# Graph network of four layers: seven columns by TensorE in layers two to four, and a new order of loads, transposes and stores

### What is the reference?

```python
x = _layernorm(x + _L0_gnn_ref(x, edge_attr_64, ...))   # 2-head attention with edge features, softmax over a target's edges
x = _layernorm(x + _L1_gnn_ref(x, edge_attr_3, ...))    # sum of 4 Gaussian-weighted copies of h[src], then + feat + bias
x = _layernorm(x + _L2_gnn_ref(x, deg_isqrt[:, None], src, dst, 3125))   # maximum of f[src] * norm[src] * norm[dst]
x = _layernorm(x + _L3_gnn_ref(x, edge_index, ...))     # 1-head attention with self loops
```

### What was edited?

C goes from 5, 6, 7, 6 to 5, 7, 7, 7 columns (the first half of seven is four columns, the second three), so that GP is 13, 11, 11, 11. SyncE loads the quotients of a group ahead of the row store in all layers (before: in layer one alone). Layer two takes the fetch order of the others (fill three groups ahead, comparisons four), three fills stand ahead of its loop instead of two, and the copy of its last row into `row_tail` goes: the next group reads it in its row buffer. TensorE's fetch has its halves apart; in layer one the transposes of the next group stand between them. In the last five groups of layers two to four a table (`LATE`) moves the fills of the last two or three groups to later groups. x is stored in four pieces, each as soon as it is ready (layer one's last multiplication is cut into four for it).

```diff
@@ -45,7 +45,8 @@
 CORRW = [132, 64, 64, 66]
 CH = [65, 64, 64, 65]
 CHUNKS = [(0, 6), (6, 13), (13, 19), (19, 25)]
-C = [5, 6, 7, 6]
+STORES = 16 * len(CHUNKS)
+C = [5, 7, 7, 7]
 CM = max(C)
 GP = [G - c for c in C]
 PARTS = [[(0, (c + 1) // 2), ((c + 1) // 2, c)] for c in C]
@@ -54,7 +55,8 @@
 HR = 3
 FILL0 = 8
 SOFT = (0, 3)
-BANK0 = [(0, 3), (0, 4), (0, 4), (0, 3)]
+BANK0 = [(0, 3), (0, 4), (0, 4), (0, 4)]
+LATE = [{}, {40: None, 41: 43, 42: 44}, {40: None, 41: 43, 42: None, 43: 44}, {40: None, 41: 43, 42: 44}]
 ROW_SLOT = [[0, 1, 2, 0, 1], [0, 1, 2, 0, 1], [0, 1, 2, 3, 4], [0, 1, 2, 3, 4]]
 READ0 = 4
 TURN0 = 3
...
@@ -467,22 +467,18 @@
                 with nc.sync.Fori(1, IT) as it:
                     for s in range(U):
                         load_indices(l, it * U + s, s)
-                        if l == 0:
-                            load_srow(l, it * U + s, s)
+                        load_srow(l, it * U + s, s)
                         store_rows(l, it * U + (s - U), s)
-                        if l > 0:
-                            load_srow(l, it * U + s, s)
                 for s in range(U):
                     store_rows(l, NG - U + s, s)
-                if l < 3:
-                    sp.wait_ge(x_ready, l + 1)
-                    sp.dma_start(x_tab[l + 1].rearrange("(p k) f -> p k f", k=NK),
-                                 (xt if l == 1 else xs)[:, :, :]).then_inc(x_stored, 16)
-            sp.wait_ge(x_ready, 4)
-            sp.dma_start(out.rearrange("(p k) f -> p k f", k=NK), xs[:, :, :]).then_inc(out_stored, 16)
-            sp.wait_ge(out_stored, 16)
-
-            sp.wait_ge(x_stored, 48)
+                for c, (b0, b1) in enumerate(CHUNKS):
+                    sp.wait_ge(x_ready, l * len(CHUNKS) + c + 1)
...
@@ -607,6 +603,7 @@
 
                 before, of = SLOT_BEFORE[l][s]
                 act.wait_ge(row_stored[l][of], it * 16 + 16 * (before + 2))
+                act.wait_ge(row_read[l], it * U + (s + READ0 + 2 + U * before + of - s))
 
             def weigh_rows(l, it, s):
 
@@ -616,9 +613,7 @@
                 act.wait_ge(logits_ready[l], g + 1)
                 nc.scalar.activation(wexp[:, s, :, 0:heads, :], wexp_in[:, s, :, 0:heads, :],
                                      ACT.Exp).then_inc(w_ready[l], 1)
-                before, of = SLOT_BEFORE[l][s]
                 wait_slot(l, it, s)
-                act.wait_ge(row_read[l], g + (READ0 + 2 + U * before + of - s))
                 act.wait_ge(w_ready[l], g + 1)
                 by_head = rows.rearrange("p j (h c) -> p h j c", h=heads)
                 nc.scalar.copy(by_head[:, :, :, D:D + 1],
...
@@ -776,33 +771,42 @@
                 stride = ROWW[l] // units
                 pe.wait_ge(split_ready[l], 1)
 
-                def fetch(it, s):
+                def fetch(it, s, q):
                     g = it * U + s
                     if isinstance(g, int) and g >= NG:
                         return
-                    pe.wait_ge(hot_ready[l], g + 1)
-                    for q, (c0, c1) in enumerate(PARTS[l]):
-                        pe.wait_ge(filled[l], fills(g - 1, q))
-                        for c in range(c0, c1):
-                            for a in range(NT):
-                                for t in range(3):
-                                    last = nc.tensor.matmul(
-                                        ps[:, BANK0[l][q] + c - c0, 0:NB * D], hot(l, s)[:, a, c * P:(c + 1) * P],
-                                        split(l)[:, t, a * NB:(a + 1) * NB, :].rearrange("p b f -> p (b f)"),
-                                        start=(a == 0 and t == 0), stop=(a == NT - 1 and t == 2))
-                        last.then_inc(fetched[l][q], 1)
-
-                def turn_and_dot(it, s):
+                    if q == 0:
...
+                        turn(*later(it, s, 1))
+                        fetch(*later(it, s, 2), 1)
+                        dots(*later(it, s, 1))
+
+                    for n in range(2):
+                        fetch(0, n, 0)
+                        fetch(0, n, 1)
+                    turn(0, 0)
+                    dots(0, 0)
                     with nc.tensor.Fori(0, IT - 1) as it:
                         for s in range(U):
-                            turn_and_dot(it, s)
-                            fetch(*later(it, s, 2))
+                            round_of(it, s)
                     for s in range(U):
-                        turn_and_dot(IT - 1, s)
-                        fetch(*later(IT - 1, s, 2))
+                        round_of(IT - 1, s)
                 else:
                     with nc.tensor.Fori(0, IT) as it:
                         for s in range(U):
-                            fetch(it, s)
...
@@ -1153,15 +1164,16 @@
 
                 g = it * U + s
                 it4, s4 = later(it, s, 4)
-                s3 = (s + 3) % U
-                fills_three = not isinstance(g, int) or g + 3 < NG
+                g3 = LATE[l].get(g, g + 3) if isinstance(g, int) else g + 3
+                s3 = (s + 3) % U if not isinstance(g, int) or g3 is None else g3 % U
+                fills_three = not isinstance(g, int) or g3 is not None and g3 < NG
                 hot_four = not isinstance(g, int) or g + 4 < NG
                 picked = None
 
                 if hot_four:
                     wait_hot(l, it4, s4)
                 if fills_three:
-                    wait_fill(l, g + 3, 0)
+                    wait_fill(l, g3, 0)
 
                 def at(j):
 
@@ -1173,7 +1185,7 @@
                     q, b = (0, j // 2) if j < 2 * NB else (1, j - 2 * NB)
                     if fills_three and b < NB and (q or j % 2 == 0):
                         if b == 0 and q:
-                            wait_fill(l, g + 3, 1)
+                            wait_fill(l, g3, 1)
                         elif b:
                             step.need(picked)
                             v.nop(nofuse=True)
...
@@ -1303,43 +1315,25 @@
             def sum_rows(it, s):
 
                 g = it * U + s
-                fills_two = not isinstance(g, int) or g + 2 < NG
-                hot_three = not isinstance(g, int) or g + 3 < NG
-                s2, s3 = (s + 2) % U, (s + 3) % U
-                rows = row_slot(1, s)
-                if hot_three:
-                    wait_hot(1, it + (s + 3) // U, s3)
+                rows, back = row_slot(1, s), row_slot(1, (s - 1) % U)
+                fetch_at = fetch_steps(1, it, s)
                 dve.wait_ge(mult_ready[1], g + 1)
                 v.sem_inc(slot_free[1], 1)
-                if fills_two:
-                    wait_fill(1, g + 2, 0)
-                summed = picked = None
+                summed = None
                 for j in range(G):
                     if j == 0:
                         dve.wait_ge(scanned[1], g + 1)
                     else:
                         step.need(summed)
-                    ins = v.scalar_tensor_tensor(rows[:, j, :], row_tail if j == 0 else rows[:, j - 1, :],
+                    if j == 1:
+                        v.sem_inc(row_read[1], 1)
+                    ins = v.scalar_tensor_tensor(rows[:, j, :], back[:, G - 1, :] if j == 0 else rows[:, j - 1, :],
                                                  keep[:, bass.ds(g * G + j, 1)], rows[:, j, :], ALU.mult, ALU.add)
-                    summed = step.mark(ins)
-                    if j < 2 * NT and j % 2 and hot_three:
-                        ins = hot_tile(1, s3, j // 2)
-                        if j // 2 == NT - 1:
-                            ins.then_inc(hot_ready[1], 1)
-                    q, b = (0, j // 2) if j < 2 * NB else (1, j - 2 * NB)
-                    if fills_two and b < NB and (q or j % 2 == 0):
-                        if b == 0 and q:
-                            wait_fill(1, g + 2, 1)
-                        elif b:
-                            step.need(picked)
-                            v.nop(nofuse=True)
-                        ins = pick(1, s2, q, b)
-                        if b < NB - 1:
-                            picked = step.mark(ins)
-                        else:
-                            ins.then_inc(filled[1], 1)
-                step.need(summed)
-                v.tensor_copy(row_tail, rows[:, G - 1, :]).then_inc(scanned[1], 1)
+                    if j < G - 1:
+                        summed = step.mark(ins)
+                    else:
+                        ins.then_inc(scanned[1], 1)
+                    fetch_at(j)
 
             def loop_rows():
 
@@ -1347,13 +1341,9 @@
                     sum_rows(it, s)
                     multiply_first(it, s + 1)
 
-                for n in range(3):
-                    make_hot(1, n)
-                for n in range(2):
-                    fill(1, n, n, 0)
-                    fill(1, n, n, 1)
+                first_fills(1, 3)
                 multiply_first(0, 0)
-                run_groups(group, G + 2 * (NB - 1) + 2)
```

(97 more changed lines are left out.)

### What does the profiler show before the change?

How to read it: one execution, slowest core, us unless ns; L and a number is a source line. 1 busy time by engine, 2 the same in 40 slices (tenths; PEclk the granted TensorE clock), 3 DMA queues, 4 the chain that set the end, 5 groups by cost and what they waited for, 6 DMA issues and landing times.

```text
span 3478.4 us, 68494 instructions
## 1 busy us (share of the span) xinstructions
PE 2659.6 (76%) x18026; PEld 1908.9 (55%) x18026; DVE 2427.9 (70%) x8072; ACT 1370.3 (39%) x5560; POOL 2385.1 (69%) x2346
## 2 busy tenths in 40 slices
PE   2499888888449877888856999999961788888873
PEld 1277666666436555555554666666651555655553
DVE  6488777777668788888853565656554587777786
ACT  1266656666417778788830000000000133333332
POOL 6777777777437777777635566666646777777763
PEclk9899988998669998899957999999985899999995
DMA  7145444444214555555541222222221233332321
GB/s 216 33 127 160 138 139 139 139 138 130 92 35 154 190 177 173 173 177 192 173 146 43 68 71 80 71 80 71 80 67 22 61 80 76 82 82 73 82 75 40
DMA packets 170505, 378.00 MB, mean 109 GB/s; under 512 B 79079, under 2 KB 101895, under 8 KB 158558
## 3 DMA queue, kind: packets, MB, share of 16 engines
q1 hardware_dynamic: 86222, 287.58, 22.4%
q0 software_dynamic: 83984, 87.77, 13.8%
HBM read 155.39 MB, written 219.59 MB: 108 GB/s over the span
## 4 chain that ended last, share of the span: by engine, by line
DVE 26%; issue 22%; POOL 18%; PE 14%; DMA 13%; DVEq 3%; SPq 2%; ACT 1%; POOLq 0%; ACTq 0%
POOL ring_big L525 14%; PE ps L789 13%; DMA xw<-quot_tab 9%; DVE rows_big L1228 5%; DVE rows_big L1204 5%; DVE ring_big L1086 3%; POOL rows_big L562 3%; DVE rows_big L1322 3%; DVE wz L1064 2%; DVEq L81 2%; DMA rows_big<-dst_rows,bound_i 1%; DVE ring_big L1085 1%; POOL er_edges L536 1%; DMA run_tab<-rows_big 1%; SPq L384 1%
## 5 line engine op out<-in xcount | busy, mean ns | idle before, releaser
L525 POOL DMA_INDIRECT ring_big<-x_tab,idx x1575 | 1543.3, 980 | 640.0 <-issue 465.2
L789 PE MATMUL ps<-gauss,wz 125*128 125x320 bf16 x7020 | 1002.3, 306 | 229.5 <-DVE wz L1064 199.1
L789 PEld LDWEIGHTS ps<-gauss,wz 125*128 125x128 bf16 x7020 | 696.4, 100 | 534.8 <-DVE ring_big L1086 168.5
L525 POOL DMA_INDIRECT ring_big<-in_x,idx x585 | 611.9, 1046 | 181.4 <-issue 177.1
L789 PE MATMUL ps<-spare_big,wz 125*128 125x320 bf16 x3375 | 521.3, 321 | 116.8 <-DVE wz L1064 112.4
L789 PE MATMUL ps<-er_mx,wz 125*128 125x320 bf16 x3240 | 481.9, 314 | 156.1 <-DVE wz L1064 151.8
L1204 DVE SCALAR_TENSOR_TENSOR rows_big<-rows_big,wexp 128x65 f32<-128x65 f32 x2088 | 521.0, 278 | 84.0 <-DVEq L1195 75.2
L1086 DVE COPY_PREDICATED ring_big<-mask,ps 128x192 f32<-128x192 uint8 (+2 forms) x1440 | 522.2, 363 | 12.2 <-DVE rows_big L1204 2.2
L650 ACT ACTIVATE rows_big<-ring_big,gauss 128x64 f32<-128x64 f32 x1944 | 467.8, 333 | 156.5 <-DVE ring_big L1086 91.6
L630 ACT ACTIVATE rows_big<-ring_big,wexp 128x64 f32<-128x64 f32 x2106 | 515.2, 337 | 0.1
L789 PEld LDWEIGHTS ps<-spare_big,wz 125*128 125x128 bf16 x3375 | 351.4, 105 | 277.3 <-issue 87.6
(11 more groups left out here) (263 smaller groups left out, 2015.0 us busy)
## 6 DMA issues: line engine op xcount, KB each, us to landing
run_tab<-rows_big SPq DMA_DIRECT2D x36, 2304.0 KB, 9.0
run_tab<-rows_big SPq DMA_DIRECT2D x36, 1188.0 KB
run_tab<-rows_big SPq DMA_DIRECT2D x45, 594.0 KB, 3.4
rows_big<-in_edge_attr SPq DMA_DIRECT2D x45, 576.0 KB, 4.2
run_tab<-rows_big SPq DMA_DIRECT2D x45, 576.0 KB, 3.1
ring_big<-x_tab,idx POOLq DMA_INDIRECT x1575
run_tab<-spare_big SPq DMA_DIRECT2D x9, 2304.0 KB
xw<-quot_tab SPq DMA_DIRECT2D x90, 187.5 KB
```

What stands on the lines that cost most here:

```text
L525: nc.gpsimd.indirect_dma_start(ring[:, s, j, 0:D], None, x_tab[l], bass.IndirectOffsetOnAxis(ap=idx[:, s, j:j + 1], axis=0)).then_inc(gath ...
L789: last = nc.tensor.matmul(ps[:, BANK0[l][q] + c - c0, 0:NB * D], hot(l, s)[:, a, c * P:(c + 1) * P], split(l)[:, t, a * NB:(a + 1) * NB, : ...
```

### How long did it take before?

| | before |
|---|---|
| time, median of 3 runs (lowest to highest) | 3483.17 us (3478.58 to 3483.76) |
| the profiled execution's own time | 3480.24 us, span 3478.4 us |
| busy: PE, DVE, POOL, ACT | 76%, 70%, 69%, 39% |
| layer two, 600 us of its loop: POOL busy + its issue gaps | 439.5 + 129.9 us |
| layer four, 600 us of its loop: POOL busy + its issue gaps | 456.2 + 143.9 us |
| layer four, starts of six successive groups | 2906.55, two groups later 2935.77, then 2950.54, 2964.65, 2983.13 us |
| layer three, starts of successive groups | 2110.19, 2126.08, 2142.04, 2158.22 us |
| VectorE's comparison of 768 / 896 elements (C of 6 / 7) | 420 / 514 ns |
| VectorE's masked copy of 192 / 256 elements (3 / 4 columns) | 364 / 432 ns |

### What did the forecast say?

GpSimd's fetches bind layer one; in layers two to four GpSimd shares the bound with a VectorE-TensorE round trip, later TensorE in layer three. Sum: 38 + 10 - 33 + 5 - 10 = plus 10 us, 3493 us, range 3440 to 3540.

### What happened to the run time?

Run time went up by 2.9%.

The change made the kernel slower: 3582.59 us, median of four runs (3572.60 to 3589.56), against 3483.47 us of the kernel before in the same comparison. The ratio is 1.0286, with a 95% interval of 1.0257 to 1.0314. The profiled execution is the fastest of the four: it took 3572.60 us, its span is 3570.8 us (before: 3480.24 and 3478.4).

A forecast was written before the change was run, and what follows sets the result against it.

The forecast's parts named there:

- plus 48: Layer two: plus 38 us for the loop's longer groups and about 10 us for the third fill ahead of it.
- The main cause: Layer two: VectorE-TensorE round trip, first half grown from 45 to 60 matmuls; a group can't be shorter than 16.2 us.
- the standstill: Layer two, once in five groups: VectorE stands 7.84 us for ScalarE's wait for a row buffer's store; longer groups absorb some.
- The step that failed: Layer two's loop: 60 matmuls take 8.1 us at full clock; five groups go from 82 to about 86 us, plus 38.
- The third fill: Ahead of layer two's loop: one more fill costs about 10 us.
- Layer three: Quotients' load ahead of the row store: a 15.9 us group loses 0.55 to 1.0 us, minus 33 us.
- Layer four: Wait for quotients goes, round trip becomes about 14.3 us, longer group once in five stays: plus 5 us.
- the stores of x in pieces and the late fills: Storing x in pieces and the late fills give back about 10 us.
- The way to the other side: Layers two and four: GpSimd's saturation is the true bound, 11 fetches for 12 shorten both; 3430 us; chance of faster 0.38.

### Why was the prediction right in direction and far too small?

The forecast was 3493 us, slower by 10 us, in a range of 3440 to 3540; measured are 3582.59 us, slower by 99. The direction was a close call, with a chance of 0.45 for slower and 0.38 for faster. The forecast named the right mechanism, and its sum went wrong mainly in layer two: plus 98 us in the profiled execution, where it had plus 48. Some 30 us of these 50 are in the loop, most of them TensorE's clock, and 19 us ahead of it.

- **The main cause was seen.** In layer two VectorE waits for TensorE's first half ahead of each group, and TensorE can only start the next first half when VectorE has picked the last one out of PSUM and made the comparisons. With seven columns the first half has 60 matmuls instead of 45. The prediction put this circle at 16.2 us a group; the trace after shows 16.3 us, where VectorE alone needed 14.5 to 15.3. The parts were a little off and made up for each other: 7.3 us from the first pick to the next matmuls, 8.3 us for these and 0.7 us up to the next pick, against 7.8, 8.1 and 0.3. With the halves turned round, three columns first and four second, the same matmuls and everything else as it was, the kernel took 3490.2 us instead of 3582.6; with six columns in layers two and four 3460.5 us. Of the 98.1 us that layer two lost, the turned halves gave back 75.4 without taking one matmul away. The length of the first half is the main cause of the loss.
- **A wrong cause, at little cost: the standstill.** The prediction put the standstill of 7.84 us once in five groups down to ScalarE's wait for a row buffer, and let the longer groups swallow part of it. The cause was wrong, but the swallowing came. Two timelines of the kernel after show the first. ScalarE's multiplications, then VectorE's next operation (start us, us, engine, line, operation, count, idle before):

```profile
1332.49 13.00 ACT L645 ACTIVATE rows_big<-ring_big,gauss 128x64 f32<-128x64 f32 x54 [19.00 <-DMA run_tab<-rows_big]
```

```profile
1341.28 1.35 DVE L1312 TENSOR_TENSOR rows_big<-ring_big,ps 128x1152 f32<-128x1152 f32 x1
1351.02 0.48 DVE L1330 SCALAR_TENSOR_TENSOR rows_big<-rows_big,keep 128x256 f32<-128x256 f32 x1 [8.38 <-DVEq L1321]
```

  ScalarE is done at 1345.5 us, VectorE goes on at 1351.0, 5.5 us later. In the trace before the same could have been seen: ScalarE was done at 1381.6, VectorE stood still until 1384.2. With ten groups a trip of VectorE's loops instead of five, the standstill came three times in layer two instead of seven, and the kernel took 3492.6 us: it belongs to VectorE's jump back at the end of a loop trip. What the engine does in it no run here shows. The Trainium skill gives about 108 ns for a compare-and-branch (Advanced Engine Details and Errata, "Control Flow Timing"); by that the jump would be next to nothing, and the 6.6 to 7.5 us measured here decide otherwise. The swallowing is read from the row stores on both sides of a standstill, first before, then after:

```profile
1374.71 0.36 SPq L384 DMA_DIRECT2D run_tab<-rows_big  x1
...
1397.51 0.36 SPq L384 DMA_DIRECT2D run_tab<-rows_big  x1
```

```profile
1710.06 0.36 SPq L384 DMA_DIRECT2D run_tab<-rows_big  x1
...
1731.92 0.36 SPq L384 DMA_DIRECT2D run_tab<-rows_big  x1
```

  The group with the standstill took 22.8 us before and 21.9 after (22.7 in the slowest trip), while the others grew from about 15 us to 16.3 and more. The 86 us forecast for five groups left about 5 us for the standstill beyond five circles of 16.2 us; measured are 21.9 - 16.3 = 5.6. This is not where the sum failed.
- **The step that failed: TensorE's clock, put at nothing.** The sum had 8.1 us for 60 matmuls in every group, the time at the full clock, and so let five groups go from 82 to 86 us. They took 91.1 on average, over the seven trips between the row stores at 1094.56 and 1731.92 us. The loop's first trip is the sum's case: the four first halves whose end VectorE waits for ran at a granted clock of 1.00, and from the first half at 1089.19 to the one at 1176.69 five groups took 87.5 us. In a later trip two of the four had 0.73 and 0.83, and five groups took 92.1 (1634.52 to 1726.59). TensorE's matmuls of these two trips, both halves of a group in one line, 14.43 us at the full clock:

```profile
1089.19 14.43 PE L785 MATMUL ps<-er_mx,wz 125*128 125x320 bf16 x105 [2.01 <-DVE wz L1075]
...
1138.48 14.43 PE L785 MATMUL ps<-er_mx,ring_big 125*128 125x320 bf16 x105 [1.89 <-DVE ring_big L1075]
...
1176.69 15.82 PE L785 MATMUL ps<-er_mx,wz 125*128 125x320 bf16 x105 [5.38 <-DVE wz L1075]
```

```profile
1634.52 17.28 PE L785 MATMUL ps<-er_mx,wz 125*128 125x320 bf16 x105 [5.38 <-DVE wz L1075]
1653.86 16.11 PE L785 MATMUL ps<-er_mx,wz 125*128 125x320 bf16 x105 [2.06 <-DVE wz L1075]
...
1726.59 17.32 PE L785 MATMUL ps<-er_mx,wz 125*128 125x320 bf16 x105 [5.41 <-DVE wz L1075]
```

  Seven trips like the first would have taken 612 us; they took 637. So about 25 us of the loop's loss are the clock's, an estimate. In the trip with the longest standstill TensorE idled for 6.26 us behind it, was granted 0.76 of its clock, part of the stretch at 1.2 GHz, and the 60 matmuls took 10.87 us instead of 8.34. On a closed circle such a loss counts in full. The successive groups of that trip took 22.7, 19.1, 16.1, 18.1 and 16.7 us. That the standstill brings the lower clock was not tried by itself: it also stood at 0.79 behind 2.31 us of idle (from 1336.2) and at 0.84 behind 2.04 us (from 1394.2), while behind 2.11 us it was 1.00 (from 1377.7). The chain before had shown the price already: 45 matmuls took 7.86 us at 0.79 there, against 6.08 at the full clock, and the sum went by the shorter.
- **The third fill was mis-sized.** About 10 us were put down for one more fill ahead of layer two's loop. From the store of x to the first row store 66.2 us passed before and 95.6 after: 29.4 us more, and 21 us more with six columns. Each of the fills ahead of the loop is a whole round trip by itself (first half fetches started at 1015.8, 1036.4 and 1057.0 us, some 20 us apart), since nothing runs beside it. With six columns layer two was still 15 us longer than before.
- **Layer three: a part of the saved issue came, the emptier way did not.** Loading the quotients ahead of the row store was to save 0.55 to 1.0 us a group, 33 us. Layer three became 18.7 us shorter. Its first 35 groups, from row store to row store, went from 552.4 to 540.9 us, 0.33 us a group: less than the 0.5 us of the store's issue, while the load itself took 4.9 us on average instead of 4.8. The store still runs beside it, now behind it, and takes 5.8 us from issue to landing instead of 3.1; whether it keeps the load slow was not tried. Another 8 us came behind the 35th group, where the late fills and the store of x in pieces may have a part.
- **Layer four: right in kind, +16 us instead of +5.** Its wait for the quotients went, but the plain groups take 14.1 to 14.5 us, with 18.4 to 18.8 us at each standstill and 16 to 17 us behind it. Here it is TensorE's whole work that binds: 315 matmuls follow each other without a gap (three groups, 44.4 to 45.6 us), the other split of the halves did nothing (849.1 against 850.2 us), six columns gave 31 us. What the stores of x in pieces and the late fills give back (10 us were put down) can't be told apart here; layer one, which has no late fills, ended 3 us earlier.
- **The way to the other side was wrong, with a grain of truth.** GpSimd was taken as the possible true bound, because it was busy or issuing for 570 of 600 us in layer two. With 11 fetches instead of 12 it waited 135 us of 600 for indices, and the kernel became slower. Taking work off an engine that is full but not alone at the bound gained nothing, as the work went to the engines that closed the circle. The Trainium skill advises to take the engine with the highest occupancy first, and says of gaps that repeat that there may be too little PSUM for the next tile (Perfetto Trace Analysis, "Identifying Performance Opportunities"). By its busy time that engine was not GpSimd: in 600 us of layer two's loop before, VectorE was busy for 497.33 us and GpSimd for 439.53, which comes to 95% only with its issue gaps. The rule would have pointed at VectorE, to which the change gave wider picks and comparisons. The second sentence fits in part: TensorE's gap of some 2 us comes back in each group, until VectorE has picked the banks of the first half empty (1318.7 us in the circle that starts at 1303.25) and, last, made the comparisons (1319.4). No run here had more banks.

### What carries over to other kernels?

Before work is moved from a full engine to another, draw the circle of waits that the other stands in (fill, drain, next fill) and add its parts: an engine with idle time can still close a circle that is longer than everyone's work, and how a batch is cut into halves can be worth nearly as much as how much work it holds (in layer two 75.4 us for the other cut, 82.8 us for six columns). Price the work on that circle at the clock that the trace before shows for it there, not at the best one. A standstill that comes once in so many groups may belong to a buffer or to the loop's jump; compare when the supposed culprit was done with when the waiting engine went on. Of a bundle of changes measure the parts: here six columns with the rest of the bundle were 0.7% faster than before, the whole 2.9% slower.

### What did the runs show of the hardware that was not expected?

VectorE stood still for 6.6 to 7.5 us at each of seven jumps back of layer two's loop, with a body of five groups, and a body of ten groups had three such standstills (6.7 us in the one read). In layer four a standstill of 5.1 to 5.5 us became one of 2.8 to 2.9 us with the body of ten groups. TensorE took 8.34 us for 60 matmuls at a granted clock of 1.00 and 10.87 us at 0.76, right behind an idle time of 6.26 us; behind idle times of 2.0 to 2.3 us the clock was 1.00 in some groups and 0.79 to 0.84 in others. A load that is issued 0.5 us ahead of a store by the same engine, rather than behind it, was no quicker (4.9 us against 4.8), but the store behind it took 5.8 us to land instead of 3.1.
